# Similarity products as three f16 terms in 64-row tiles, bias shifts after the 14th similarity

## The chip, the cores and the metric

The kernel runs on the 8 cores of one Trainium2 chip. Each core works on one image of the batch, with the same program and no exchange between cores. The metric is the time of the slowest core in microseconds. Engine names in the rows: PE is TensorE's matmul, PEld its weight load, DVE is VectorE, ACT is ScalarE, POOL is GpSimd, SP is SyncE.

## The reference

The input x has shape (8, 56, 56, 64): 3136 tokens of 64 channels for each image. The work has three parts, and only the first is touched by the change:

```python
x = x + _L0_conv_ref(_gn(x), L0_conv_W)          # group norm, then the similarity stage
t = _to_tokens(x)
t = t + _L1_attn_ref(_ln_t(t), ...)              # ffn, attention, conv module, ffn
t = t + _L1_ffn_ref(_ln_t(t), ...)               # 16 experts, top 2

def _L0_conv_ref(x, W):
    t = jnp.einsum('bhwc,cd->bhwd', x, W).reshape(B, hw, C)
    xf = x.reshape(B, hw, C)
    inv_norm = jax.lax.rsqrt(jnp.maximum(jnp.sum(xf * xf, axis=-1, keepdims=True), EPS))
    xn = xf * inv_norm
    sim = jnp.einsum('bic,bjc->bij', xn, xn)     # 3136 x 3136 cosines
    sim = jnp.power(jax.nn.relu(sim), GAMMA)     # GAMMA = 2
    y = jnp.einsum('bij,bjc->bic', sim, t)
    return y.reshape(B, H, Wd, C)
```

## The kernel before

The program is a row of blocks with a barrier between them. The similarity stage is the second block.

**The block ahead of it** (lines 241 to 394) turns the image, does the group norm into G, and makes what the stage reads. T0 holds x @ W with keys on the partitions, 25 key tiles of 128 (KT); the "support" matmuls of line 284 make it. The normalized tokens are held as f16 high part and low part in XHL: `XHL[:, 0]` high, `XHL[:, 1]` low, 64 channels on partitions 0 to 63 and the same again on 64 to 127, 3136 tokens along. Last, VectorE makes XK from it (lines 388 and 389, in the memory of QB): high parts on partitions 0 to 63, low parts on 64 to 127.

**The stage** loops over NCH = 4 chunks of queries and, in each, over 25 key tiles: 100 steps n. A chunk has 392 queries of the first half of the image (h = 0) and 392 of the second (h = 1). For each n:

- `pe_sims` (line 407): for each h two matmuls of 392 columns over 128 rows, the key tile of XK against the high and then the low parts of the queries. Since XK has high above low, the two matmuls add up all four products high x high, low x high, high x low, low x low. The result for h is in PSUM bank 2s + h, s = n mod 3.
- ScalarE (line 532) takes the ReLU of both banks in one instruction into a slot of RL (5 slots; written PR in the rows, whose memory it is).
- VectorE (line 442) squares it into a slot of SM (5 slots, also PR in the rows).
- `pe_y` (line 426): two f32 matmuls, T0 against the squares, h = 0 into partitions 0 to 63 and h = 1 into 64 to 127 of bank 6 or 7; they add up over the 25 keys of a chunk. A f32 matmul shows as two matmul records. After each chunk VectorE adds the sum to X (line 435).

TensorE's order is written out: similarities n and n+1, then y of n-2 and n-1, and so on. Semaphores with credits hold the slots apart: a similarity waits for the ReLU of three steps before, a square for the y of five before.

**The bias shifts.** Biases behind the layer norms of the later parts are folded into other weights by tiny products. `small` has ten matmuls with one column each (line 456); `pe_shifts` has two wider ones, 256 and 128 columns (line 462). All write bank 7, which the y sums don't use in the first chunk. The ten stand one after each of the similarities n = 15 to 24, and the two after n = 24, the last of the first chunk. VectorE applies them behind the square of n = 24, in four small instructions (lines 468 to 472), and the first y of the second chunk waits for these. GpSimd prepares weights all through the stage's first half (lines 485 to 514): scaled centering tables, eleven diagonal tap matrices, then the f16 high and low parts of the expert weights (e_hi at line 500, e_lo at 501), then, once the shifts are there, more scalings (507 and on).

**A like piece elsewhere.** The expert part has f16 matmuls over 64 rows in the same three terms (line 1135): for each term, k = 0 reads partitions 0 to 63 and writes bank 2s, k = 1 reads 64 to 127 and writes bank 2s + 1, 448 columns each. f32 matmuls with 64 output partitions (line 1055) and single f16 ones (line 1091) stand between.

Of the kernel before, what the change touches and what calls it, by code (L numbers as in the profile page):

```python
# [13 lines left out]
ds = bass.ds  # L14


NCORES, SIDE, C = 8, 56, 64
T = SIDE * SIDE
HALF = T // 2
NCH = 4  # L20
CH = HALF // NCH
# [3 lines left out]
KT = (T + 127) // 128  # L25
# [24 lines left out]
def key0(j):  # L50
    return min(128 * j, T - 128)
# [22 lines left out]
def build(nc, x, tables, trig, iota, sel, params, dw, w_conv, w_f1u, w_f1d, w_f2u, w_f2d,  # L74
          wqk, wv, wo, w_pw1, w_pw2, w_gate, b_gate, w_e1, w_e2, w_e3, out):
    with ExitStack() as ctx:
        def sb(name, shape, dt=F32):
            return ctx.enter_context(nc.sbuf_tensor(name, shape, dt))

        def sem(name):  # L80
            return ctx.enter_context(nc.semaphore(name))
# [30 lines left out]
        XHL = sb("XHL", [128, 2, T], F16)  # L112
        OS = XHL[:, :, :].rearrange("p a t -> p (a t)").bitcast(F32)
        QB = sb("QB", [128, HEADS, T], F16)
# [3 lines left out]
        SQ = QB[:, 1, :].bitcast(F32)  # L118
        SD = QB[:, 2, :].bitcast(F32)
        RS = QB[:, 3, :].bitcast(F32)  # L120
        XK = QB[:, 0, :]
        hall = sb("hall", [128, T])
        hS, QP = hall[0:FEAT, :], hall[:, :].bitcast(F16).rearrange("p (e t) -> p e t", e=2)
        lone = sb("lone", [128, 2])
# [37 lines left out]
        ps = ctx.enter_context(nc.psum_tensor("ps", [128, 8, 512], F32))  # L162
# [6 lines left out]
        def isem(name):  # L169
            return sem(name)  # L170
# [3 lines left out]
            isem(n) for n in ("gn_stat", "gn_step", "gn_mean", "gn_var", "gn_sd", "gn_done")]  # L174
        gsq_ready, nrm_ready, nclip_ready, nsd_ready, ninv_ready, xn_ready = [
            isem(n) for n in ("gsq_ready", "nrm_ready", "nclip_ready", "nsd_ready", "ninv_ready", "xn_ready")]
        dup_ready, hi_ready, lo_ready, xk_ready = isem("dup_ready"), isem("hi_ready"), isem("lo_ready"), isem("xk_ready")
        t_ready, t_copied = isem("t_ready"), isem("t_copied")
        sim_ready, relu_ready, simsq_ready, y_part, y_added = [
            isem(n) for n in ("sim_ready", "relu_ready", "simsq_ready", "y_part", "y_added")]  # L180
# [34 lines left out]
        def tb(name):  # L215
            return tab[:, TAB[name], :]

        def pc(name, n=128):
            return par[0:n, PCOL[name]:PCOL[name] + 1]

        def hcol(c):
            return slice(c * CH, (c + 1) * CH)
# [18 lines left out]
        with nc.Block() as block:  # L241
# [8 lines left out]
            @block.sync  # L250
            def _(sp):
                for s, n in CREDITS:
                    sp.sem_inc(s, n)
                load_image(sp)
                for dst, src in loads:
                    sp.dma_start(dst, src).then_inc(weights_loaded, 16)
# [97 lines left out]
            @block.vector  # L354
            def _(dve):
                dve.memset(pc("eps5"), EPS).then_inc(eps_made, 1)
                dve.memset(pc("eps_sq"), EPS * EPS).then_inc(eps_made, 1)
                for c in range(NCH):
                    dve.wait_ge(x_copied, min(NB, ((c + 1) * CH + 4 * TOK - 1) // (4 * TOK)))
                    dve.bn_stats(st6[:, c, :], X[:, hcol(c)]).then_inc(gn_stat, 1)  # L360
                dve.wait_ge(gn_stat, NCH)
                dve.bn_aggr(gn[:, 0:2], st6[:, :, :]).then_inc(gn_step, 1)
                dve.wait_ge(gn_mean, 1)
                dve.tensor_copy(gn[:, 2:3], ps[:, 4, 0:1]).then_inc(gn_step, 1)
                dve.wait_ge(gn_step, 2)
                dve.tensor_tensor(gn[:, 3:4], gn[:, 0:1], gn[:, 2:3], ALU.subtract).then_inc(gn_step, 1)
                dve.wait_ge(gn_step, 3)
                dve.scalar_tensor_tensor(gn[:, 4:5], gn[:, 3:4], gn[:, 3:4], gn[:, 1:2], ALU.mult, ALU.add).then_inc(gn_step, 1)
                dve.wait_ge(gn_sd, 2)
                for c in range(NCH):  # L370
                    dve.tensor_scalar(G[:, hcol(c)], X[:, hcol(c)], gn[:, 2:3], gn[:, 6:7], ALU.subtract, ALU.mult).then_inc(gn_done, 1)
                for c in range(NCH):
                    dve.wait_ge(nrm_ready, c + 1)
                    dve.tensor_scalar(SQ[:, hcol(c)], ps[:, 4 + c, 0:CH], 1e-12, None, ALU.max).then_inc(nclip_ready, 1)
                for c in range(NCH):
                    dve.wait_ge(ninv_ready, c + 1)
                    dve.tensor_tensor(Z[:, hcol(c)], G[:, hcol(c)], RS[:, hcol(c)], ALU.mult).then_inc(xn_ready, 1)
                for u in range(2 * NCH):
                    c, h = u // 2, u % 2
                    cols = slice(HALF * h + CH * c, HALF * h + CH * (c + 1))  # L380
                    dve.wait_ge(hi_ready, u + 1)
                    dve.tensor_tensor(XHL[:, 1, cols], ps[:, 4 + u % 4, 0:CH], XHL[:, 0, cols], ALU.subtract).then_inc(lo_ready, 1)


                for h in range(2):
                    half = slice(HALF * h, HALF * (h + 1))
                    dve.wait_ge(lo_ready, 2 * NCH)
                    dve.tensor_copy(XK[0:64, half], XHL[0:64, 0, half]).then_inc(xk_ready, 1)
                    dve.tensor_copy(XK[64:128, half], XHL[64:128, 1, half]).then_inc(xk_ready, 1)

            @block.gpsimd
            def _(pool):
                pool.memset(T0[0:KDUP, KT - 1, :], 0.0).then_inc(t_copied, 1)
# [2 lines left out]
        with nc.Block() as block:  # L396
# [3 lines left out]
            def pe_sims(pe, n):  # L400

                i, j = divmod(n, KT)
                pe.wait_ge(relu_ready, n + 1)
                s = n % SIM_SLOTS
                for h in range(2):
                    for part in range(2):
                        mm = pe.matmul(ps[:, 2 * s + h, 0:CH], XK[:, key0(j):key0(j) + 128],  # L407
                                       XHL[:, part, ds(i * CH + HALF * h, CH)], start=(part == 0), stop=(part == 1))
                mm.then_inc(sim_ready, 1)
                if KT - len(small) <= n < KT:  # L410
                    pe_small_shift(pe, n - (KT - len(small)))
                if n == KT - 1:
                    pe_shifts(pe)

            def pe_y(pe, n):
# [12 lines left out]
                mm.then_inc(y_part, 1)  # L428

            ADD_AFTER = 2  # L430

            def dve_add(dve, i):
                dve.wait_ge(y_part, SQ_SLOTS + KT * (i + 1))
                xc = X[:, ds(i * CH, CH)]
                dve.tensor_tensor(xc, ps[:, 6 + i % 2, 0:CH], xc, ALU.add).then_inc(y_added, 1)

            def dve_square(dve, n):
                dve.wait_ge(relu_ready, SIM_SLOTS + n + 1)

                dve.wait_ge(y_part, n + 1)  # L440
                r = RL[:, n % RELU_SLOTS, :]
                dve.tensor_tensor(SM[:, n % NSM, :], r, r, ALU.mult).then_inc(simsq_ready, 1)  # L442
# [7 lines left out]
            small = bias_of + [(tb("center"), f"b_{n}") for n in CS]  # L450

            def pe_small_shift(pe, k):
                if k == 0:
                    pe.wait_ge(weights_loaded, 16 * len(loads))
                w, b_ = small[k]
                pe.matmul(ps[:, 7, k:k + 1], w, pc(b_), start=True, stop=True)

            def pe_shifts(pe):

                pe.wait_ge(shift_made, 2)  # L460
                for w, cols in zip(attention_weights, SHIFT_COLS):
                    mm = pe.matmul(ps[0:FEAT, 7, cols], shift[:, :], w[0:C], start=True, stop=True)
                mm.then_inc(bias_ready, 1)

            def dve_shifts(dve):
                dve.wait_ge(bias_ready, 1)
                first = PCOL["pw1_ba"]
                dve.tensor_tensor(par[:, first:first + NBIAS], ps[:, 7, 0:NBIAS], par[:, first:first + NBIAS], ALU.add).then_inc(shift_applied, 1)
                first = PCOL["cb_ffn1"]
                dve.tensor_copy(par[:, first:first + len(CS)], ps[:, 7, NBIAS:NBIAS + len(CS)]).then_inc(shift_applied, 1)  # L470
                for w, cols in zip(attention_weights, SHIFT_COLS):
                    dve.tensor_tensor(w, ps[0:FEAT, 7, cols], w, ALU.add).then_inc(shift_applied, 1)
# [43 lines left out]
            @block.tensor  # L516
            def _(pe):
                for n in range(0, NSIM + 2, 2):
                    if n < NSIM:
                        pe_sims(pe, n)  # L520
                        pe_sims(pe, n + 1)
                    if n >= 2:
                        pe_y(pe, n - 2)
                        pe_y(pe, n - 1)
# [10 lines left out]
            @block.vector  # L535
            def _(dve):
                for n in range(NSIM):
                    i, j = divmod(n, KT)
                    if i and j == ADD_AFTER + 1:
                        dve_add(dve, i - 1)  # L540
                    dve_square(dve, n)
                    if n == KT - 1:
                        dve_shifts(dve)
                dve_add(dve, NCH - 1)

# [1059 lines left out]
```

## Time and profile before

| | |
|---|---|
| time, median of 3 runs | 1026.86 us (1026.18 to 1028.16) |
| the profiled execution | 1027.23 us |
| span of its slowest core (core 6) | 1025.4 us |
| spans of the 8 cores | 1020.5 to 1025.4 us |
| mean granted clock of TensorE, by core | 0.967 to 0.974 |
| TensorE matmul busy | 936.2 us (91%) |
| TensorE weight load busy | 339.1 us (33%) |
| VectorE busy | 703.9 us (69%) |
| ScalarE busy | 670.1 us (65%) |
| GpSimd busy | 165.6 us (16%) |

The profile is of one execution, on its slowest core. Busy times of TensorE are those of pipelined matmuls: a matmul of 392 columns lasts about 330 ns in a record, and the next one begins before it ends. So the pace is read from the starts of groups of matmuls and not from their durations. A granted clock of 1.00 is 2.4 GHz, one of 0.50 is 1.2 GHz. The rest of the execution beside the span (1.8 us) lies before the first and after the last instruction.

### The profile page before, as it was taken

How to read it: one execution, taken by the hardware profiler on the slowest of the kernel's cores; microseconds unless marked ns; L12 is line 12 of the kernel's file. 1: busy time of each engine (PE TensorE's matmuls, PEld its weight loads, DVE VectorE, ACT ScalarE, POOL GpSimd, SP SyncE). 2: the span in 40 equal slices, each digit the busy share in tenths (PEclk: the TensorE clock that was granted, in tenths of full speed). 3: DMA queues.
4: the chain of work that ended last, by engine and by line, in shares of the span. 5: the costliest groups of instructions: out<-in, count | busy, mean ns of one | idle time of the engine just before them, and what ended most of it. 6: DMA issues, size and time to landing. Idle time of an engine off the chain costs nothing. (4 is left out here: it accounts for less than half of the span.)

```text
span 1025.4 us, 14423 instructions; the slowest of 8 cores (1020.5 to 1025.4 us)
## 1 busy us (share of the span) xinstructions
PE 936.2 (91%) x5460; PEld 339.1 (33%) x5460; DVE 703.9 (69%) x932; ACT 670.1 (65%) x1286; POOL 165.6 (16%) x125
## 2 busy tenths in 40 slices
PE   4999999898598999999999999999999498899998
PEld 3444444443333222222222222222245244233333
DVE  3776666427698898887887888830159826877775
ACT  3645555776356667777777787789874187555564
POOL 0577000006000000000000000000108201233443
PEclk9999999998789799999999999999999699999999
DMA  7000000001700000000000000000000000000000
GB/s 197 1 1 1 1 1 1 0 1 30 159 1 1 1 1 1 1 2 1 1 1 1 2 1 1 1 1 1 1 0 1 0 1 1 1 6 10 6 6 10
DMA packets 10373, 11.59 MB, mean 11 GB/s; under 512 B 7904, under 2 KB 8736, under 8 KB 10144
## 3 DMA queue, kind: packets, MB, share of 16 engines
q1 hardware_dynamic: 9632, 8.41, 3.6%
q0 software_dynamic: 384, 1.61, 0.7%
q8 instruction: 43, 0.70, 0.3%
q10 hardware_dynamic: 288, 0.66, 0.2%
q14 instruction: 26, 0.21, 0.1%
HBM read 5.05 MB, written 0.80 MB: 6 GB/s over the span
## 5 line engine op out<-in xcount | busy, mean ns | idle before, releaser
L978 ACT ACTIVATE PR<-ps 128x512 f32<-128x512 f32 (+2 forms) x700 | 337.6, 545 | 111.2 <-PE ps L941 107.9
L696 DVE TENSOR_REDUCE pmx<-ps 128x2 f32<-128x896 f32 x343 | 357.4, 1088 | 65.6 <-PE ps L684 60.5
L941 PE MATMUL ps<-QB,KB 98*128 98x512 f16 (+2 forms) x700 | 197.5, 365 | 18.0 <-DMA KB<-G 8.5
L913 PE MATMUL ps<-PR,V 128*32 128x512 f32 (+2 forms) x1400 | 169.7, 559 | 0.0
L442 DVE TENSOR_TENSOR PR<-PR 128x784 f32<-128x784 f32 x100 | 99.8, 1040 | 49.4 <-ACT PR L532 49.4
L941 PEld LDWEIGHTS ps<-QB,KB 98*128 98x128 f16 x700 | 56.8, 98 | 224.8 <-ACT PR L978 159.9
L532 ACT ACTIVATE PR<-ps 128x784 f32<-128x784 f32 x100 | 77.4, 822 | 72.1 <-PE ps L407 72.1
L684 PE MATMUL ps<-G,hall 64*128 64x448 f16 x560 | 91.9, 363 | 9.9 <-DVE pmx L696 9.7
L1185 ACT ACTIVATE PR<-ps 128x448 f32<-128x448 f32 x112 | 61.0, 546 | 50.4 <-PE ps L1135 49.5
L1216 DVE TENSOR_TENSOR PR<-PR,ps 128x448 f32<-128x448 f32 x112 | 69.2, 620 | 33.2 <-ACT PR L1185 33.2
L1459 POOL TENSOR_SCALAR X<-X,par 128x392 f32<-128x392 f32 x4 | 5.1, 1285 | 478.7 <-POOLq L887 478.7
L426 PE MATMUL ps<-PR,V 128*64 128x392 f32 x400 | 78.4, 512 | 2.2 <-DVE PR L442 2.1
L407 PE MATMUL ps<-XHL,QB 128*128 128x392 f16 x400 | 75.9, 331 | 0.9 <-PEq L241 0.9
L1135 PE MATMUL ps<-XHL,e_hi 64*128 64x448 f16 x448 | 71.8, 354 | 0.0
L1229 POOL TENSOR_TENSOR PR<-PR 128x448 f32<-128x448 f32 x48 | 54.6, 1138 | 103.2 <-DVE PR L1205 103.2
L1055 PE MATMUL ps<-PR,e 128*64 128x448 f32 x224 | 55.2, 571 | 4.9 <-DVE PR L1205 4.9
L407 PEld LDWEIGHTS ps<-XHL,QB 128*128 128x128 f16 x400 | 35.2, 99 | 51.3 <-ACT PR L532 28.8
L1135 PE MATMUL ps<-XHL,e_lo 64*128 64x448 f16 x224 | 49.8, 352 | 0.0
L992 DVE COPY XHL<-ps 128x512 f32<-128x512 f32 (+2 forms) x7 | 4.4, 622 | 59.8 <-PE ps L913 59.8
L913 PEld LDWEIGHTS ps<-PR,V 128*32 128x32 f32 x1400 | 28.0, 109 | 48.4 <-issue 27.8
L684 PEld LDWEIGHTS ps<-G,hall 64*128 64x128 f16 x560 | 22.2, 94 | 65.0 <-issue 36.5
L1422 DVE SCALAR_TENSOR_TENSOR G<-PR,dw_sb,G 128x1568 f32<-128x1568 f32 x12 | 40.9, 3411 | 0.4
(219 smaller groups left out, 953.2 us busy)
## 6 DMA issues: line engine op xcount, KB each, us to landing
QB<-Z SPq DMA_DIRECT2D x8, 196.0 KB, 6.5
KB<-G SPq DMA_DIRECT2D x8, 196.0 KB, 8.5
KB<-in_w_e SPq DMA_DIRECT2D x2, 512.0 KB, 7.8
xt<-in_x SPq DMA_DIRECT2D x2, 392.0 KB, 7.2
KB<-XHL POOLq DMA_DIRECT2D x4, 196.0 KB, 6.5
QB<-XHL POOLq DMA_DIRECT2D x4, 196.0 KB, 8.9
out<-V SPq DMA_DIRECT2D x7, 112.0 KB, 2.0
tab<-in_tables ACTq DMA_DIRECT2D x1, 576.0 KB, 4.2
```

What stands on the lines that cost most here:

```text
L407: mm = pe.matmul(ps[:, 2 * s + h, 0:CH], XK[:, key0(j):key0(j) + 128], XHL[:, part, ds(i * CH + HALF * h, CH)], start=(part == 0), stop=(p ...
L426: mm = pe.matmul(ps[64 * h:64 * h + 64, 6 + i % 2, 0:CH], T0[:, k, :], SM[:, n % NSM, CH * h:CH * (h + 1)], start=(k == 0), stop=(k == KT ...
L442: dve.tensor_tensor(SM[:, n % NSM, :], r, r, ALU.mult).then_inc(simsq_ready, 1)
L532: act.activation(RL[:, n % RELU_SLOTS, :].rearrange("p (h n) -> p h n", h=2), ps[:, 2 * s:2 * s + 2, 0:CH], ACT.Relu).then_inc(relu_ready, 1)
L684: mm = pe.matmul(ps[:, bank + e, 0:QC], q, k, start=True, stop=True)
L696: dve.tensor_reduce(pmx[:, 2 * n:2 * n + 2, kc:kc + 1], ps[:, 3 + 2 * (g % 2):5 + 2 * (g % 2), 0:QC], AX.X, ALU.max).then_inc(max_read[g % ...
L913: mm = pe.matmul(ps[32 * h:32 * h + 32, 7, 0:w], V[:, k, 32 * h:32 * h + 32], PR[:, k % PV_SLOTS, h, 0:w], start=(k == 0), stop=(k == KT - 1))
L941: pe.matmul(ps[:, score_bank(i, n), 0:AWIDTHS[i]], KB[0:MROW + 2, h, key0(j):key0(j) + 128], QB[0:MROW + 2, h, chunk(i)], start=True, stop ...
L978: act.activation(PR[:, j % PV_SLOTS, h, 0:AWIDTHS[i]], ps[:, score_bank(i, n), 0:AWIDTHS[i]], ACT.Exp).then_inc(exp_ready, 1)
L1135: mm = pe.matmul(ps[:, 2 * s + k, 0:QC], w[rows, e, :], XHL[rows, part, ds(i * QC, QC)], start=(n == 0), stop=(n == len(terms) - 1))
L1185: act.activation(SL[:, e % NH, :], ps[:, 2 * hidden_slot(i, e), 0:QC], ACT.Silu).then_inc(gsilu_ready, 1)
L1216: dve.tensor_tensor(HB[:, e % NH, :], SL[:, e % NH, :], ps[:, 2 * hidden_slot(i, e) + 1, 0:QC], ALU.mult).then_inc(hid_ready, 1)
```

## The change

`pe_sims` reads XHL for the keys too. For each n it issues six matmuls over 64 rows in place of four over 128: three terms (high keys x high queries, high x low, low x high), and in each term h = 0 from partitions 0 to 63 and h = 1 from partitions 64 to 127. The product low x low is not computed. XK, its four copies and its semaphore are gone. The ten small matmuls and the two wider ones all come right after the similarity n = 13, and VectorE applies them behind the square of n = 13.

```diff
@@ -118,7 +118,6 @@
         SQ = QB[:, 1, :].bitcast(F32)
         SD = QB[:, 2, :].bitcast(F32)
         RS = QB[:, 3, :].bitcast(F32)
-        XK = QB[:, 0, :]
         hall = sb("hall", [128, T])
         hS, QP = hall[0:FEAT, :], hall[:, :].bitcast(F16).rearrange("p (e t) -> p e t", e=2)
         lone = sb("lone", [128, 2])
...
@@ -381,13 +380,6 @@
                     dve.wait_ge(hi_ready, u + 1)
                     dve.tensor_tensor(XHL[:, 1, cols], ps[:, 4 + u % 4, 0:CH], XHL[:, 0, cols], ALU.subtract).then_inc(lo_ready, 1)
 
-
-                for h in range(2):
-                    half = slice(HALF * h, HALF * (h + 1))
-                    dve.wait_ge(lo_ready, 2 * NCH)
-                    dve.tensor_copy(XK[0:64, half], XHL[0:64, 0, half]).then_inc(xk_ready, 1)
-                    dve.tensor_copy(XK[64:128, half], XHL[64:128, 1, half]).then_inc(xk_ready, 1)
-
             @block.gpsimd
             def _(pool):
                 pool.memset(T0[0:KDUP, KT - 1, :], 0.0).then_inc(t_copied, 1)
@@ -402,14 +394,16 @@
                 i, j = divmod(n, KT)
                 pe.wait_ge(relu_ready, n + 1)
                 s = n % SIM_SLOTS
-                for h in range(2):
-                    for part in range(2):
-                        mm = pe.matmul(ps[:, 2 * s + h, 0:CH], XK[:, key0(j):key0(j) + 128],
-                                       XHL[:, part, ds(i * CH + HALF * h, CH)], start=(part == 0), stop=(part == 1))
+                terms = ((0, 0), (0, 1), (1, 0))
+                for t, (key_part, part) in enumerate(terms):
+                    for h in range(2):
+                        rows = slice(C * h, C * (h + 1))
+                        mm = pe.matmul(ps[:, 2 * s + h, 0:CH], XHL[rows, key_part, key0(j):key0(j) + 128],
+                                       XHL[rows, part, ds(i * CH + HALF * h, CH)], start=(t == 0), stop=(t == len(terms) - 1))
                 mm.then_inc(sim_ready, 1)
-                if KT - len(small) <= n < KT:
-                    pe_small_shift(pe, n - (KT - len(small)))
-                if n == KT - 1:
+                if n == SHIFT_AT:
+                    for k in range(len(small)):
+                        pe_small_shift(pe, k)
                     pe_shifts(pe)
 
             def pe_y(pe, n):
@@ -428,6 +422,7 @@
                 mm.then_inc(y_part, 1)
 
             ADD_AFTER = 2
+            SHIFT_AT = 13
 
             def dve_add(dve, i):
                 dve.wait_ge(y_part, SQ_SLOTS + KT * (i + 1))
@@ -539,7 +534,7 @@
                     if i and j == ADD_AFTER + 1:
                         dve_add(dve, i - 1)
                     dve_square(dve, n)
-                    if n == KT - 1:
+                    if n == SHIFT_AT:
                         dve_shifts(dve)
                 dve_add(dve, NCH - 1)
 
```

TensorE's order around the first 26 similarities, before. XHL,QB are the similarity products (QB is the memory of XK), PR,V the y products, par the small shifts.

```order
L407 MATMUL ps<-XHL,QB 128x392 x8
L426 MATMUL ps<-PR,V 64x392 x4
L407 MATMUL ps<-XHL,QB 128x392 x8
L456 MATMUL ps<-par,pw_sb 128x1
L426 MATMUL ps<-PR,V 64x392 x4
...
L407 MATMUL ps<-XHL,QB 128x392 x4
L456 MATMUL ps<-par,tab 128x1
L426 MATMUL ps<-PR,V 64x392 x4
L407 MATMUL ps<-XHL,QB 128x392 x4
L456 MATMUL ps<-par,tab 128x1
L462 MATMUL ps<-wqk_sb,shift 96x256
L462 MATMUL ps<-wv_sb,shift 96x128
L407 MATMUL ps<-XHL,QB 128x392 x4
L426 MATMUL ps<-PR,V 64x392 x4
```

Small shifts stand singly between the similarities, and four similarity matmuls belong to each n.

The same engine and place after the change.

```order
L401 MATMUL ps<-XHL 128x392 x12
L420 MATMUL ps<-PR,V 64x392 x4
L401 MATMUL ps<-XHL 128x392 x12
L451 MATMUL ps<-par,pw_sb 128x1 x2
L451 MATMUL ps<-par,f1u 128x1 x2
L451 MATMUL ps<-par,f2u 128x1 x2
L451 MATMUL ps<-par,tab 128x1 x4
L457 MATMUL ps<-wqk_sb,shift 96x256
L457 MATMUL ps<-wv_sb,shift 96x128
L420 MATMUL ps<-PR,V 64x392 x4
L401 MATMUL ps<-XHL 128x392 x12
```

A similarity has six matmuls, a pair twelve. The ten small shifts and the two wide ones now stand in a row, ahead of a y burst, and no shift comes later.

VectorE from the end of the block ahead to the first addition of y, before (QB in the copies is XK, PR the squares).

```order
L382 TENSOR_TENSOR XHL<-ps,XHL 128x392 x8
L388 COPY QB<-XHL 64x1568
L389 COPY QB<-XHL 64x1568
L388 COPY QB<-XHL 64x1568
L389 COPY QB<-XHL 64x1568
...
L442 TENSOR_TENSOR PR<-PR 128x784 x25
L468 TENSOR_TENSOR par<-ps,par 128x6
L470 COPY par<-ps 128x4
L472 TENSOR_TENSOR wqk_sb<-ps,wqk_sb 96x256
```

The copies end the block ahead, and the shifts come behind all 25 squares of the first chunk.

The same engine and places after the change.

```order
L381 TENSOR_TENSOR XHL<-ps,XHL 128x392 x8
...
L437 TENSOR_TENSOR PR<-PR 128x784 x14
L463 TENSOR_TENSOR par<-ps,par 128x6
L465 COPY par<-ps 128x4
L467 TENSOR_TENSOR wqk_sb<-ps,wqk_sb 96x256
L467 TENSOR_TENSOR wv_sb<-ps,wv_sb 96x128
L437 TENSOR_TENSOR PR<-PR 128x784 x14
L430 TENSOR_TENSOR X<-ps,X 128x392
```

The four copies are gone, and the shifts are applied after 14 squares instead of 25.

## Rows read from the trace of the kernel before

**Rows 1.** Timeline, 100 to 106 us: start, length, engine, line, operation, idle before.

```profile
100.81 1.11 PEld L407 LDWEIGHTS ps<-XHL,QB 128*128 128x128 f16 x8 [0.61 <-ACT PR L532]
100.82 1.50 PE L407 MATMUL ps<-XHL,QB 128*128 128x392 f16 x8
101.69 1.54 ACT L532 ACTIVATE PR<-ps 128x784 f32<-128x784 f32 x2 [1.36 <-PE ps L407]
...
102.25 1.54 PE L426 MATMUL ps<-PR,V 128*64 128x392 f32 x8
102.55 1.86 DVE L442 TENSOR_TENSOR PR<-PR 128x784 f32<-128x784 f32 x2 [1.04 <-ACT PR L532]
...
103.72 1.50 PE L407 MATMUL ps<-XHL,QB 128*128 128x392 f16 x8
```

**Rows 2.** Windows: busy of PE, PEld, DVE, ACT, POOL, clock, DMA.

```profile
16.00:18.00 2.00, 0.80 (x4) 0.75 (x4) 0.92 (x3) 0.86 (x3) 0.00 (x0) 1.00 1.05 242
115.00:125.00 10.00, 10.00 (x58) 4.16 (x55) 7.07 (x9) 4.73 (x7) 0.00 (x0) 1.00 0.00 0
```

**Rows 3.** Timeline of TensorE, experts, 930 to 936 us (weight load last).

```profile
932.43 0.55 PE L1135 MATMUL ps<-XHL,e_hi 64*128 64x448 f16 x4
...
933.01 0.35 PE L1091 MATMUL ps<-QB,sel 64*128 64x448 f16 x1
933.02 0.72 PE L1135 MATMUL ps<-XHL,e_hi 64*128 64x448 f16 x4
...
933.86 0.97 PE L1055 MATMUL ps<-PR,e 128*64 128x448 f32 x4
...
930.10 0.11 PEld L1135 LDWEIGHTS ps<-XHL,e_hi 64*128 64x128 f16 x4 [0.70 <-DVE PR L1216]
```

**Rows 4.** Line 1135: durations min/median/max ns, first and last start us.

```profile
L1135 PEld LDWEIGHTS ps<-XHL,e_hi x448: 92/94/148, 866.7 to 1016.2; 64*128 64x128 f16 x150
```

**Rows 5.** Timeline around the start and the end of the stage.

```profile
30.68 3.65 PE L284 MATMUL ps<-wconv_sb,G 128*128 128x64 f32 x32
...
33.80 0.57 DVE L389 COPY QB<-XHL 64x1568 f16<-64x1568 f16 x1
...
34.72 0.22 ACT L352 ACTIVATE V<-ps 64x64 f32<-64x64 f32 x1
35.21 0.17 POOL L485 MEMSET shift<- 64x96 f32 x1 [34.33 <-POOLq L241]
...
183.45 3.09 PE L426 MATMUL ps<-PR,V 128*64 128x392 f32 x16
```

**Rows 6.** Timeline, the bias shifts, 55 to 76 us.

```profile
55.37 0.36 PEld L456 LDWEIGHTS ps<-par,pw_sb 128*128 128x128 f32 x2
...
55.74 1.54 PE L426 MATMUL ps<-PR,V 128*64 128x392 f32 x8
...
58.89 1.54 PE L426 MATMUL ps<-PR,V 128*64 128x392 f32 x8
...
74.56 0.67 PE L462 MATMUL ps<-wqk_sb,shift 64*96 64x256 f32 x2
...
75.38 0.84 PE L407 MATMUL ps<-XHL,QB 128*128 128x392 f16 x4
```

**Rows 7.** Timeline beside GpSimd's e_lo, and the window that follows.

```profile
63.09 2.66 DVE L442 TENSOR_TENSOR PR<-PR 128x784 f32<-128x784 f32 x1
...
65.00 4.68 POOL L501 TENSOR_TENSOR e_lo<-KB,e_hi 128x2048 f16<-128x2048 f32 x1
65.67 4.84 DVE L442 TENSOR_TENSOR PR<-PR 128x784 f32<-128x784 f32 x1
...
70.56 2.82 PE L426 MATMUL ps<-PR,V 128*64 128x392 f32 x8 [2.15 <-DVE PR L442]
71.00:71.50 0.50, 0.50 (x4) 0.05 (x2) 0.50 (x2) 0.00 (x0) 0.47 (x1) 0.50 0.00 0
...
73.31 1.20 PE L407 MATMUL ps<-XHL,QB 128*128 128x392 f16 x4
```

More of the change, by code:

```diff
@@ L176, in build @@
             isem(n) for n in ("gsq_ready", "nrm_ready", "nclip_ready", "nsd_ready", "ninv_ready", "xn_ready")]
-        dup_ready, hi_ready, lo_ready, xk_ready = isem("dup_ready"), isem("hi_ready"), isem("lo_ready"), isem("xk_ready")
+        dup_ready, hi_ready, lo_ready = isem("dup_ready"), isem("hi_ready"), isem("lo_ready")
         t_ready, t_copied = isem("t_ready"), isem("t_copied")
```

## The prediction

> **What bounds the kernel now.** The page's shares first: TensorE is busy for 91% of the span, VectorE for 69%. A share says nothing of one stage, so then the timeline of a quiet stretch of this one, where it repeats itself; the reader is to see which engine has no gap. Its unit is a pair of key tiles n, n+1: eight similarity matmuls start at 100.82, the y burst of the pair before at 102.25, the next similarity burst at 103.72. So a pair takes 2.90 us: 1.43 us of similarities and 1.47 us of y, and TensorE has no gap. ScalarE needs 1.54 us of the 2.90 for its two ReLUs and VectorE 1.86 us for its two squares; VectorE's row says that it then stood 1.04 us waiting for the ReLU [rows 1]. The granted clock is 1.00 there and TensorE is busy in the whole stretch [rows 2]. TensorE is the bound, by 1.04 us a pair over VectorE. The stage has 50 pairs. It begins at 35.2 us and its last y ends at 183.45 + 3.09 = 186.5 us [rows 5], so it is 50 x 2.90 = 145 plus about 6 us that I account for below.
>
> **The products.** Each similarity was four matmuls over 128 rows; now it is six over 64 rows, in three couples. In a couple one matmul uses rows 0 to 63 and bank 2s, the other rows 64 to 127 and bank 2s+1. What that is worth depends on whether a couple runs side by side. The trace has the same code shape: the expert matmuls, three terms by two row halves, 448 columns, f16, 64*128 tiles. From 932.43 to 933.86 us TensorE did two such groups and one spread matmul, 13 matmuls of 448 columns, in 1.43 us; the first group of six alone took 0.59 us until the next started [rows 3]. At 2.4 GHz (granted clock 1.00) 448 columns are 0.187 us, so 13 in a line would be 2.43 us, and seven in a line are 1.31 us. So the couples do overlap in full: seven slots (three, one, three) and 0.12 us around them. The similarity burst of before gives the same: eight slots of 392 columns (0.163 us) are 1.31 us, and again 0.12 us to the 1.43. Seven slots of 448 and eight of 392 are both 3136 columns, and both bursts stand between f32 bursts in 128*64 tiles, so entering and leaving the row tiles costs no more than entering and leaving full rows. After the change the burst has six slots: 6 x 0.163 + 0.12 = 1.10 us. The pair falls from 2.90 to 2.57 us, still above VectorE's 1.86. 50 x 0.327 = **-16.3 us**. The weight loads rise from 400 (eight a pair) to 600, each 0.094 us in this shape [rows 4], but those of a couple overlap: four begin and end within 0.11 us [rows 3].
>
> On that overlap the row first: eight matmuls over all 128 rows ran at one per 0.163 us, though each needed a weight load of about 0.1 us into the rows that the matmul ahead of it was using [rows 1]; the loads were hidden. The Trainium skill, "TensorE: Matmul & The Clock Gate", section "Part 3: Packing small matmuls — row/col tiling", says that a weight load overlaps a running matmul only where the two are in different row groups. By that rule each lane would pay every load, in both kernels; by the rows none is paid. I go by the rows, and keep what the rule would do as a rival.
>
> **The copies into XK.** Four VectorE copies go, and the tile with them. The last ends at 33.80 + 0.57 = 34.37 us, but ScalarE's last copy of T0 ends at 34.72 + 0.22 = 34.94 us and the stage's first instruction runs at 35.21 us [rows 5]. The copies were covered with 0.57 us to spare: 0. ScalarE's copy waits for TensorE's support matmuls, which don't move.
>
> **The bias shifts.** Ten one-column f32 matmuls stood one after each of the similarities 15 to 24, and the two wide ones after the 25th; now all twelve stand after the 14th. Before, two small ones stretched a pair from 2.90 to 58.89 - 55.74 = 3.15 us, 0.125 us each, 1.25 us for ten. The two wide ones took 75.38 - 74.56 = 0.82 us [rows 6]. In a row the small ones have nothing to hide their weight loads behind. The nearest row is the run of 16 support matmuls, also f32 with 128*128 weights: 32 instructions, 3.65 us less the last one's own time of some 0.29, over 31 steps: 0.108 us each, 0.217 us a matmul [rows 5]. Ten are 2.2 us. The bounds are 1.25 us (as before) and 3.6 us (no load hidden at all, 0.36 us for the two loads of one small matmul as they stand alone [rows 6]); I take 2.2, since that row is a run of the same loads. The block is then 3.0 us where 2.07 us were spent: **+0.9 us**. Its waits are no issue: POOL's memset of `shift` waits for the same weights and ran at 35.21 us [rows 5]; the block comes near 51 us. VectorE, behind its 14th square, will wait some 0.8 us for the block and spend 0.75 us on its four adds; the y burst and the next similarities (2.5 us) cover that. POOL is busy with the expert weights until 65.00 + 4.68 = 69.7 us [rows 7] and its wait for the shifts is then already met, so its scaling of weights starts up to 4 us sooner; nothing in the stage waits for it.
>
> **The stall at 63 to 74 us.** This is most of the 6 us. POOL casts and subtracts the expert weights (e_lo takes 4.68 us), and two squares beside it last 2.66 and 4.84 us instead of 0.93: VectorE loses 1.73 + 3.91 = 5.6 us. TensorE then stands 2.15 us for a square, and the clock is at its lower level after (0.50, so 1.2 GHz): the y burst lasts 73.31 - 70.56 = 2.75 us instead of 1.47, and the next similarity with its small matmul some 0.4 us more [rows 7]. Together 3.9 us. The POOL work doesn't change and is in absolute time, but the cover shrinks. Today a square of n is done 1.65 us ahead of its y (102.55 + 0.95 against 105.15, one pair after 102.25). With the shorter pair, ReLU starts 0.16 us sooner in the burst and the y burst 0.66 us sooner, so the lead is 1.15 us: 0.5 us less. And the two pairs that pass in the stall give VectorE 0.33 us less idle time each to catch up. **+1.2 us**; bounds 0 (the cast meets another phase of the pair) and 2.5 us (the whole of 7.5 us at 0.33 in 2.57 lost, with 1.5 us of catching up).
>
> **Fill and drain.** The first y waits for the first squares, not for TensorE, and those come only 0.16 us sooner (one slot less), where two bursts would gain 0.65 us: +0.5 us; the last y likewise +0.1. **+0.6 us.**
>
> Sum: -16.3 + 0.9 + 1.2 + 0.6 = **-13.6 us**. The profiled execution took 1027.2 us (span 1025.4), 0.4 above the median of 1026.9. From it 1013.6, from the median 1013.3; I say 1013.5 us. Nothing behind 186.5 us changes but its moment.
>
> **Rivals.**
> (a) A lane of 64 rows can't load the next term's weights while it still multiplies, so each term pays its load. A load of 0.094 us [rows 4] and a matmul of 0.163 us, three times, make 0.77 us a similarity against 0.65: +0.12 us x 100 = 12 us slower, plus 2 us of block and ends: 1041 us. It decides as soon as a lane's step takes more than 0.218 us (0.653 / 3). Against it stands the expert group of six in 0.59 us, 0.197 us a step with 448 columns. 3%. (The rule of the skill named above would make it so.)
> (b) The tiles don't overlap: six slots, 0.98 us a similarity, +33 us, 1060 us; the change then doesn't do what it says. Against it the same rows. 2%.
> (c) The loads go out one by one: six of 0.094 us are 0.564 us a similarity, and at 448 columns (0.560) one could not see it in a lone group of the experts. The gain is 0.089 us x 100 = 8.9 us, less about 2: 1020 us. Against it: four loads in 0.11 us, and the burst of 13, which at 13 x 0.094 + 0.12 would have been 1.34 us and not 1.43. 7%.
> (d) The block of shifts lowers the clock: a gap of 2.15 us was followed by the lower level once [rows 7], and here are 2.2 us in which the array does almost nothing. Against: from 16 to 18 us TensorE was busy for 0.80 us of two, and the granted clock stayed 1.00 [rows 2]. Priced by the rows of the stall, 1.7 to 2 us: 1015.4 us. 18%.
> (e) The stall doesn't grow, or TensorE's gap stays short enough for the clock to hold: 2 us better, 1011.5 us. 12%.
>
> **How the numbers follow.** My own case has 58%, within 2 us of 1013.5 (block -1 to +1.4, stall -1.2 to +1.3). With (d) and (e) inside, 1010.5 to 1018 holds 8 in 10 and more; (c) is outside above, and clock falls in later stages, moved in phase, may add a microsecond either way. A measurement of this kernel can tell 0.2%, 2 us, from no change. Cases (a) and (b) make slower 0.05; same gets 0.02, for (c) with a lot lost besides; faster 0.93.
>
> **What would show it.** Similarity bursts of twelve matmuls whose starts lie 1.10 us ahead of the y burst, 2.57 us a pair; a couple's two starts together; the last y near 173 us instead of 186.5. A 3.0 us stretch after the 14th similarity. Squares still 1.86 us a pair with 0.7 us idle ahead. A gap of 3.4 us before a y burst around 65 to 72 us. Pairs of 2.7 us would speak for (c), above 2.9 for (a); a clock of 0.50 behind the block for (d). The forecast is wrong if the couples' starts lie a slot apart.

## The result and the profile after

The changed kernel takes 1017.3 us (median of 4 runs, 1015.7 to 1018.5) against 1027.5 us before (1026.2 to 1028.7): a ratio of 0.990, interval 0.988 to 0.992, 10 us faster. The forecast was 1013.5 us, a gain of 13.5 us. Direction and order of size were right, and the time lies in the range; a quarter of the gain is missing.

The profiled execution took 1015.69 us, its slowest core was core 1. For what follows I take the stage's own time, from the start of its first similarity matmul to the start of the last addition to X (line 435, 430 after). In the trace before it is 151.2 to 151.3 us on seven cores and 149.9 on core 0, the one core whose clock did not fall behind the casts. After the change it is 140.5 us on cores 0 to 2 and 140.9 to 141.2 on the others. On core 1 it went from 151.34 to 140.46 us, 10.9 less, and what follows the stage took as long as before (839.2 us from the start of the last addition to the end of the span, both times). So the change in time lies in this stage.

The page's costliest groups and the timeline of a quiet stretch, after the change:

```profile
L437 DVE TENSOR_TENSOR PR<-PR 128x784 f32<-128x784 f32 x100 | 98.8, 1030 | 40.0 <-ACT PR L527 40.0
...
L401 PE MATMUL ps<-XHL 64*128 64x392 f16 x600 | 60.3, 336 | 0.9 <-PEq L240 0.9
...
90.47 1.17 PE L401 MATMUL ps<-XHL 64*128 64x392 f16 x12
91.57 1.54 PE L420 MATMUL ps<-PR,V 128*64 128x392 f32 x8
93.04 1.17 PE L401 MATMUL ps<-XHL 64*128 64x392 f16 x12
...
92.04 1.86 DVE L437 TENSOR_TENSOR PR<-PR 128x784 f32<-128x784 f32 x2 [0.71 <-ACT PR L527]
```

These answer to [rows 1]. Twelve similarity matmuls start 1.10 us ahead of the y burst, and a pair takes 93.04 - 90.47 = 2.57 us; both are the forecast's numbers to the hundredth. The busy time of the similarities fell from 75.9 to 60.3 us, by 15.6. VectorE still needs 1.86 us a pair and idles 0.71 us where it idled 1.04.

The copies into XK were free, as forecast. At the start of the stage, after the change (compare [rows 5]), ScalarE's last copy of T0 is still the last thing ahead of it: it ends at 33.75 us and the stage starts at 34.06, 0.31 us later, as before (34.94 and 35.25).

```profile
33.53 0.22 ACT L351 ACTIVATE V<-ps 64x64 f32<-64x64 f32 x1
34.02 0.17 POOL L480 MEMSET shift<- 64x96 f32 x1 [33.14 <-POOLq L240]
...
34.06 0.67 PE L401 MATMUL ps<-XHL 64*128 64x392 f16 x6 [0.92 <-PEq L240]
```

Where the gain is missing shows in TensorE's timeline around the block of shifts and the GpSimd casts, on the same core:

```profile
48.66 1.17 PE L401 MATMUL ps<-XHL 64*128 64x392 f16 x12
49.76 0.61 PE L451 MATMUL ps<-par,pw_sb 128*128 128x1 f32 x4
...
51.12 1.26 PE L451 MATMUL ps<-par,tab 128*128 128x1 f32 x8
52.31 1.16 PE L457 MATMUL ps<-wqk_sb,shift 64*96 64x256 f32 x2
...
53.83 2.88 PE L420 MATMUL ps<-PR,V 128*64 128x392 f32 x8
56.64 2.11 PE L401 MATMUL ps<-XHL 64*128 64x392 f16 x12
58.68 1.54 PE L420 MATMUL ps<-PR,V 128*64 128x392 f32 x8
...
59.39 4.68 POOL L496 TENSOR_TENSOR e_lo<-KB,e_hi 128x2048 f16<-128x2048 f32 x1
...
60.06 4.84 DVE L437 TENSOR_TENSOR PR<-PR 128x784 f32<-128x784 f32 x1
...
64.95 1.16 PE L420 MATMUL ps<-PR,V 128*64 128x392 f32 x4 [2.82 <-DVE PR L437]
```

The block stands from 49.76 to 53.83 us, 4.07 us and not 3.0. From 51.8 us on it ran at the lower clock, which by half of these 2.0 us accounts for the difference. Behind it the y burst takes 56.64 - 53.83 = 2.81 us instead of 1.47, and the similarities 2.04 instead of 1.10. That is the lower clock: the windows below have, behind length and busy times, the granted clock ahead of the two DMA numbers.

```profile
51.00:51.50 0.50, 0.50 (x7) 0.50 (x6) 0.50 (x2) 0.00 (x0) 0.50 (x1) 1.00 0.00 0
...
52.00:52.50 0.50, 0.50 (x3) 0.48 (x4) 0.10 (x1) 0.00 (x0) 0.48 (x1) 0.50 0.00 0
...
58.00:58.50 0.50, 0.50 (x6) 0.08 (x2) 0.00 (x0) 0.50 (x1) 0.50 (x1) 0.50 0.00 0
58.50:59.00 0.50, 0.50 (x4) 0.20 (x4) 0.30 (x1) 0.37 (x2) 0.50 (x1) 0.91 0.00 0
...
48.00:60.00 12.00, 12.00 (x70) 6.03 (x66) 5.45 (x9) 3.53 (x5) 11.00 (x12) 0.72 0.01 2
60.00:72.00 12.00, 9.18 (x60) 3.19 (x60) 9.55 (x7) 4.55 (x6) 11.48 (x7) 0.86 0.00 0
```

The reader is to see that TensorE counts as busy for all 12.00 us of the first long window, and the clock fell all the same, in the middle of the one-column matmuls. It came back at about 58.6 us. A mean of 0.72 over 12 us is a fall of some 6.8 us at half the clock, 3.4 us lost; the second fall, behind the gap of 2.82 us, lasts some 3.4 us and loses 1.7 (0.14 x 12). The clock fell at the block on all eight cores, 2.0 to 3.1 us after its start: cores 0 to 2 have 0.72 and then 0.86 in these windows, cores 3 to 7 have 0.86 and then 0.72. Before, it fell once in this part, on seven cores, for 3.4 us, which is 1.7 us lost.

### The profile page after: what moved, and what is told of

Same layout as the page of the kernel before. It is cut to its first block and busy times, and to the rows that moved or that the text cites. A ratio compares the mean times of both kernels' runs of the same rounds, so it can differ in the third digit from the quotient of the medians.

```text
span 1013.7 us, 14819 instructions; the slowest of 8 cores (1009.9 to 1013.7 us)
## 1 busy us (share of the span) xinstructions
PE 925.0 (91%) x5660; PEld 329.5 (33%) x5660; DVE 700.9 (69%) x928; ACT 669.6 (66%) x1286; POOL 162.5 (16%) x125
## 5 line engine op out<-in xcount | busy, mean ns | idle before, releaser
L401 PE MATMUL ps<-XHL 64*128 64x392 f16 x600 | 60.3, 336 | 0.9 <-PEq L240 0.9
L401 PEld LDWEIGHTS ps<-XHL 64*128 64x128 f16 x600 | 25.8, 96 | 46.0 <-ACT PR L527 27.8
```

The lines of the kernel that those rows point to most:

```text
L401: mm = pe.matmul(ps[:, 2 * s + h, 0:CH], XHL[rows, key_part, key0(j):key0(j) + 128], XHL[rows, part, ds(i * CH + HALF * h, CH)], start=(t ...
```

## The experiments

All ratios are to the kernel before, with 95% intervals. The stage's own time is given beside them, since it repeats to 0.1 us over the cores of a run wherever the clock does the same on them, while whole runs scatter by 0.2%.

**The products alone** (shifts back in their old place).

```diff
-                if n == SHIFT_AT:
-                    for k in range(len(small)):
-                        pe_small_shift(pe, k)
+                if SHIFT_AT - len(small) < n <= SHIFT_AT:
+                    pe_small_shift(pe, n - SHIFT_AT + len(small) - 1)
+                if n == SHIFT_AT:
                     pe_shifts(pe)
-            SHIFT_AT = 13
+            SHIFT_AT = 24
```

> The three products in 64-row tiles as in the changed kernel; the bias shifts stay where they were (one small matmul after each of similarities 15 to 24, the wide ones after the 25th). Theory C (the clock): the forecast lost 3 us because the block of ten small matmuls lowers TensorE's clock from about 52 to 58 us on every core; without the block the pairs still take 2.57 us and the granted clock stays 1.00 from 48 to 60 us, so the gain is 16.3 less 1.2 to 2 (longer stall) less 0.6 (fill) = about 14 us, ratio 0.986 to 0.987. Rival S (the stall): what is missing comes from the thinner cover beside GpSimd's casts and would be there without the block: gain about 10 us, ratio 0.990.

Measured: 0.991 (0.989 to 0.993), stage 139.3 to 139.4 us. The clock stayed at 1.00 from 48 to 60 us, as theory C said, but the gain did not come: 12.0 us of stage and not 14. So theory C was right on the clock and missed the number. Rival S had the number but not the reason: the gap before y was 2.14 us, no longer than before. That does not yet clear the thinner cover, since the pairs beside the casts were not short here, as the next rows show. The timeline has a term that neither theory had:

```profile
57.11 1.54 PE L420 MATMUL ps<-PR,V 128*64 128x392 f32 x8
58.58 0.67 PE L401 MATMUL ps<-XHL 64*128 64x392 f16 x6
59.18 0.38 PE L451 MATMUL ps<-par,f1u 128*128 128x1 f32 x2
59.49 0.67 PE L401 MATMUL ps<-XHL 64*128 64x392 f16 x6
60.09 0.38 PE L451 MATMUL ps<-par,f2u 128*128 128x1 f32 x2
60.41 0.88 PE L420 MATMUL ps<-PR,V 128*64 128x392 f32 x4
```

A pair with two small matmuls takes 60.41 - 57.11 = 3.30 us against 2.57 without: 0.365 us each on average, where before, between bursts that also used all 128 rows, it was 0.125 [rows 6]. Ten cost 3.65 us, 2.4 more than before. (The first of them stands alone in its pair, between similarities and y, and adds only 0.31 us; so one between two similarity bursts adds 0.42.) And the clock was at its lower level from 71.1 to 78.0 us, twice as long as before the change (1.7 us more lost). -16.3 + 2.4 + 1.7 + 0.5 for the fill is -11.7, against -12.0 measured.

**The block alone** (the products of before).

```diff
-                if KT - len(small) <= n < KT:
-                    pe_small_shift(pe, n - (KT - len(small)))
-                if n == KT - 1:
+                if n == SHIFT_AT:
+                    for k in range(len(small)):
+                        pe_small_shift(pe, k)
                     pe_shifts(pe)
...
-                    if n == KT - 1:
+                    if n == SHIFT_AT:
                         dve_shifts(dve)
```

> The products of before (XK, four matmuls over 128 rows, pairs of 2.90 us); all twelve shift matmuls stand in a row after the 14th similarity. Theory C: slower by 0.9 us for the longer block and by 1.7 to 3.4 us for the clock that falls behind it: +3 to +4 us, ratio 1.003 to 1.004, granted clock 0.50 for some us from about 53 us. Rival S: +1 us or less, ratio 1.000 to 1.001, clock 1.00 behind the block.

Measured: 1.002 (1.001 to 1.0035), slower, between the two theories. The cores of one run told more than the mean. Core 6 kept its full clock throughout and took 151.5 us for the stage. Cores 1, 2 and 7 fell once, behind the casts, and took 152.8. Core 0 fell behind the block and again behind the casts, and took 154.5, so the fall at the block costs 1.7 us. Three of the eight cores (0, 3 and 5) fell there. The same instructions on core 0 (first two rows) and core 6 (last two):

```profile
54.35 2.39 PE L426 MATMUL ps<-PR,V 128*64 128x392 f32 x8
54.00:58.00 4.00, 4.00 (x16) 1.37 (x15) 0.76 (x4) 0.00 (x0) 3.48 (x6) 0.61 0.00 0
...
55.60 1.54 PE L426 MATMUL ps<-PR,V 128*64 128x392 f32 x8
54.00:58.00 4.00, 4.00 (x26) 2.40 (x26) 1.57 (x5) 0.06 (x1) 3.62 (x5) 1.00 0.00 0
```

So the block can bring the fall behind pairs of 2.90 us too, but does not always; behind pairs of 2.57 us it came on every core. On core 6 the block itself (from the end of a burst of 1.43 us to the y burst) took 2.94 us at full clock, the forecast's 3.0. Core 6 also shows the casts' gap at 2.98 us, where it was 2.15. Two things differ there: the pairs beside the casts have lost their small matmuls (2.90 us instead of 3.15), and the casts meet another moment of the pair. This run does not separate them.

**The shifts spread, but early** (as the first experiment, with SHIFT_AT = 13 kept).

> The changed kernel, but with the ten small shift matmuls one after each of similarities 4 to 13 (counting from 0); the two wide ones after the 14th as in the changed kernel. So the shifts are ready at the same similarity, without a row of ten. Theory C: no fall of the clock between 48 and 60 us, about 14 us faster than before, ratio 0.986 to 0.987, as e1. If it is the early place of the shifts and not their being in a row that costs (GpSimd's later scalings then follow its casts at once and meet VectorE while it catches up), it stays at 0.989 to 0.990.

Measured: 0.990 (0.987 to 0.993), stage 139.1 to 139.5 us. No clock fall at the shifts (1.00 from 48 to 60 us on all cores), but again 0.365 us for each small matmul. The gaps before y were 0.63 and 2.77 us. So the row of ten brings the clock fall, and the early place alone does not (a row in the late place was not run). Spreading them gives most of it back, since each one then costs more. The terms add up: -16.3 + 2.4 for the small matmuls + 1.25 for the longer gaps + 0.6 for fill and drain = -12.1 us, as measured.

**Four terms in 64-row tiles.**

```diff
-                terms = ((0, 0), (0, 1), (1, 0))
+                terms = ((0, 0), (0, 1), (1, 0), (1, 1))
```

(with the shifts as in the first experiment)

> Products in 64-row tiles but with four terms (low x low too, eight matmuls a similarity in four couples); shifts where they were before. If a couple costs one slot of 0.163 us and nothing else, pairs take eight slots and 0.12 us, 2.90 us again: ratio 0.999 to 1.001, and the whole gain is the dropped fourth term. If couples had a cost of their own (weight loads one by one: 0.188 us a couple), pairs would be 3.10 us and the kernel 10 us slower, 1.010.

Measured: 0.9996 (0.998 to 1.001), stage 151.5 us on every core.

```profile
100.59 1.50 PE L401 MATMUL ps<-XHL 64*128 64x392 f16 x16
102.02 1.54 PE L420 MATMUL ps<-PR,V 128*64 128x392 f32 x8
103.49 1.50 PE L401 MATMUL ps<-XHL 64*128 64x392 f16 x16
```

Sixteen matmuls in 1.43 us and a pair in 2.90 us, exactly as eight matmuls over 128 rows [rows 1]. A couple of 64-row matmuls costs one slot and nothing more, with twice the weight loads. The whole gain in the pairs is the dropped term. It is these pairs that show it; that the whole stage also came out at its old length is luck: the small matmuls cost 2.4 us more, the gap at the casts was 1.6 us instead of 2.15, and no core's clock fell behind it (1.7 us).

**GpSimd's casts in pieces** (the changed kernel, block and all).

```diff
-                step(pool.tensor_copy(e_hi[:, :, :], stage))
-                step(pool.tensor_tensor(e_lo[:, :, :], stage, e_hi[:, :, :], ALU.subtract))
+                for q in range(0, EXPERTS, 2):
+                    part = slice(q, q + 2)
+                    step(pool.tensor_copy(e_hi[:, part, :], stage[:, part, :]))
+                    step(pool.tensor_tensor(e_lo[:, part, :], stage[:, part, :], e_hi[:, part, :], ALU.subtract))
```

> The changed kernel with its block of shifts, but GpSimd makes e_hi and e_lo two experts at a time (eight pieces of 256 elements each, in place of one of 2048). The stage's time here is from the first similarity to the last addition of y: 151.3 us before, 140.5 to 141.2 after the change. Theory L: a square stands still because one long GpSimd instruction holds what VectorE needs, and TensorE's gap of 2.8 to 4.4 us and the clock fall behind it come from that. In pieces the squares slip between: no gap above 0.5 us, stage 50 x 2.57 + 3 (block) + 1.7 to 3.4 (clock behind the block) + 1.2 = 134.6 to 136.3 us, kernel ratio about 0.985. Rival: VectorE loses the same 5.6 us in small parts, it has only 0.7 us idle a pair, and TensorE waits for it as long in all: stage 140 us, ratio 0.990.

Measured: 0.986 (0.984 to 0.988), stage 134.2 us on six cores and 135.8 on two, no gap beside the casts. Theory L holds with its numbers. The two cores with 135.8 are those with a clock of 0.72 from 48 to 60 us, the six have 0.86: 3.4 and 1.7 us lost by the clock, and the stages differ by 1.6. From 60 to 80 us the clock was 1.00 on every core.

**The shifts two by two, always between a similarity burst and a y burst.**

```diff
-                if n == SHIFT_AT:
-                    for k in range(len(small)):
-                        pe_small_shift(pe, k)
+                if n % 2 and SHIFT_AT - len(small) < n <= SHIFT_AT:
+                    for k in range(2):
+                        pe_small_shift(pe, n - SHIFT_AT + len(small) - 2 + k)
+                if n == SHIFT_AT:
                     pe_shifts(pe)
```

> The changed kernel with whole casts, the ten small shift matmuls two by two behind the similarities 5, 7, 9, 11 and 13 (that is, always between a similarity burst and a y burst), the wide ones after the 14th. Theory: a small matmul between two bursts in row tiles costs 0.36 us (seen when they stood one by one), one between a row-tile burst and a y burst costs its weight loads, 0.22 us; and no stretch is idle enough for the clock to fall. So 2.2 to 2.6 us for ten, clock 1.00 from 48 to 60 us, stage 137.5 to 139 us, ratio 0.987 to 0.989. Rival: they cost 0.36 us there too, stage 139.3 us as in the run with the early spread.

Measured: 0.988 (0.986 to 0.990), stage 136.9 us on five cores and 138.1 on the three where the clock fell behind the casts' gap; none fell at the shifts.

```profile
40.27 1.54 PE L421 MATMUL ps<-PR,V 128*64 128x392 f32 x8
41.74 1.17 PE L401 MATMUL ps<-XHL 64*128 64x392 f16 x12
42.84 0.61 PE L452 MATMUL ps<-par,f1u 128*128 128x1 f32 x4
43.38 1.54 PE L421 MATMUL ps<-PR,V 128*64 128x392 f32 x8
```

A pair with two of them takes 3.11 us: 0.27 us each, 2.7 us for ten, a little over the forecast of 2.2 to 2.6 but well under 3.65. The same five pairs as in the early spread, with the same matmuls, so it is their neighbours that price them.

The run also shows the casts beside short pairs at a clock that had not fallen. Its two gaps before y:

```profile
62.74 0.88 PE L421 MATMUL ps<-PR,V 128*64 128x392 f32 x4 [0.65 <-DVE PR L438]
...
67.50 1.76 PE L421 MATMUL ps<-PR,V 128*64 128x392 f32 x8 [2.78 <-DVE PR L438]
```

Together they are 3.4 us, as in the early spread.

**Both** (two by two, casts in pieces).

> Both: small shift matmuls two by two, and GpSimd's e_hi and e_lo in eight pieces each. If the terms add (pairs of 2.57 us, shifts 3.2 us, fill and drain 1.2 us, nothing else), the stage takes 133 us, with the clock at 1.00 all through, 18 us less than before: ratio 0.982. If the pieces only spread VectorE's loss: 138 us, ratio 0.987.

Measured: 1009.2 us (median of 4), 0.984 (0.9825 to 0.986), stage 132.9 us on all eight cores, against 133 expected. The clock is at 1.00 from 48 to 80 us on all of them. This is the fastest version of those run, 16 to 17 us below the kernel before and about 6 us below the changed one by the two ratios. A square beside a piece, and GpSimd's pieces:

```profile
66.96 2.06 DVE L438 TENSOR_TENSOR PR<-PR 128x784 f32<-128x784 f32 x2 [0.51 <-ACT PR L530]
...
67.05 1.14 POOL L498 CAST e_hi<-KB 128x256 f16<-128x256 f32 x1
68.27 1.28 POOL L499 TENSOR_TENSOR e_lo<-KB,e_hi 128x256 f16<-128x256 f32 x1
```

Two squares take 2.06 us instead of 1.86, and VectorE still has 0.51 us idle; two pieces go through in each pair. The price is paid by GpSimd: its two casts take 20.1 us from first to last piece (59.7 to 79.8 us) where they took 7.0 in two long instructions (62.65 to 69.68 before). Nothing in the stage waits for them.

**The casts in pieces in the kernel before** (the same edit as above, nothing else).

> The kernel before with e_hi and e_lo in eight pieces each, nothing else. Theory L: TensorE's gap of 2.15 us goes and the clock doesn't fall behind it (1.7 us on seven of eight cores): stage 147.5 us against 151.3, ratio 0.996. Rival (the loss is only spread): 151 us, 1.000.

Measured: 0.997 (0.996 to 0.998), stage 147.5 us on every core, as theory L had it: 3.9 us less, of which the gap is 2.15 and the clock behind it 1.7. On core 0, whose clock had not fallen before, it is 2.4 us less. TensorE's window, where before it was busy 17.85 of these 20 us at a clock of 0.91:

```profile
60.00:80.00 20.00, 20.00 (x121) 9.90 (x121) 14.12 (x17) 10.32 (x14) 18.41 (x22) 1.00 0.00 1
```

## Why the prediction was right, and where it was not

- **The products, -16.3 us: right.** 2.57 us a pair, read at many places, and the run with four terms shows that nothing else hides in the couples. Rivals (a), (b) and (c) are out: pairs of 2.57 us leave no room for paid or serial weight loads. The Trainium skill, "TensorE: Matmul & The Clock Gate", section "Part 3: Packing small matmuls — row/col tiling", says that a weight load overlaps running matmuls only when its row group is another. Here sixteen loads, eight in each half of the rows, were all hidden beside sixteen matmuls in 1.43 us, so the measurement decides against it.
- **The XK copies, 0: right**, by the last copy of T0.
- **The bias shifts, +0.9 us: the block's length was right, the clock was not.** The row took 2.94 us at full clock in the run with the block alone, and 4.07 - 1.0 us in the changed kernel, against 3.0 forecast. But the step took the clock for unchanged and put its fall among the rivals, as (d), with 18%. It came on all eight cores. The price given there, 1.7 to 2 us, holds for cores 3 to 7 of the changed kernel (1.7); cores 0 to 2, the slowest core among them, lost 3.4 us.

  The argument against (d) rested on a figure that was wrong: the granted clock of 1.00 from 16 to 18 us, with TensorE busy for 0.80 us of two [rows 2]. The matmuls themselves show the lower level. The same support matmuls in the trace before, from the end of that window and six microseconds later:

```profile
17.71 1.51 PE L284 MATMUL ps<-wconv_sb,G 128*128 128x64 f32 x6 [1.20 <-DVE G L371]
...
23.63 1.90 PE L284 MATMUL ps<-wconv_sb,G 128*128 128x64 f32 x16
```

  Without the last one's own time (0.42 and 0.28 us) that is 0.218 us from start to start, and then 0.108. The trace's record of the clock begins at 22.9 us on this core, and a window without a record reads 1.00. So a stretch of little TensorE work had been read as one at full clock, and it gave no reason to hold (d) for unlikely.
- **The stall at the casts, +1.2 us: right where the clock had not fallen ahead of it, off in the changed kernel.** In the early spread and the shifts two by two the gaps are 3.4 us in all instead of 2.15, +1.25. A square is done 1.15 us ahead of its y there as in the changed kernel (92.04 + 0.95 against 91.57 + 2.57 = 94.14), as forecast. Over all runs with whole casts, the longer the pair beside them, the shorter the gap: pairs of 2.57, 2.90, 3.15, 3.30 and 3.63 us had gaps of 3.4, 3.0, 2.15, 2.14 and 1.6 us. That speaks for the cover, though the moment of the pair moved as well. In the changed kernel the low clock came in between: on core 1 the gap was 2.82 us, +0.7; on cores 3 to 7 it was 0.5 and 3.9 us in two parts, +2.2. The later clock fall was again there, and on these cores twice as long, though 2.0 us of it passed in the gap and cost nothing beyond it.

  The forecast also took the GpSimd work to be fixed in absolute time. In fact e_hi began 23.4 us into the stage on core 1 instead of 27.4: GpSimd's eleven tap matrices (dwdiag) took 10.2 us, where they took 14.1 in the run with the products alone. Behind the block VectorE stood idle for 4.0 us, and GpSimd, it seems, went ahead in that time.
- **Fill and drain, +0.6 us: right as far as seen.** The first y came 36.66 - 34.06 = 2.60 us into the stage and not 2.74: +0.5.
- **The sum on core 1**: -16.3 + 0.9 + 0.7 + 0.6 + the clock's (3.4 + 1.7 - 1.7 = 3.4) = -10.7 us, against -10.9 measured. So the missing 3 us are the clock behind the block, less half a microsecond by which the stall was priced too high on this core. On cores 3 to 7 it is -16.3 + 0.9 + 2.2 + 0.6 + 2.4 (the clock's 1.7 + 3.4 - 1.0 in the gap - 1.7) = -10.2 us, against -10.0 to -10.4. The clock's part is shown by the experiments that take it away: two by two, with the casts in pieces, the stage is at 132.9 us, and the block with the same pieces at 134.2 to 135.8.

What the forecast also did not have is that the small matmuls would cost 0.365 us each if left where they were. In the early spread that is 3.65 us; a row of ten with its clock fall costs 2.1 + 1.7 to 3.4 = 3.8 to 5.5 us. Moving them into a row was thus worth nothing by itself.

Why the clock fell at the block on all eight cores behind pairs of 2.57 us and on three behind pairs of 2.90, and why a fall lasts sometimes 3.4 and sometimes 6.8 us, stays open. It differed between cores that ran the same program.

## What to carry to other kernels

When a contraction of 64 is doubled up to fill 128 rows and one of the products is not needed, two 64-row matmuls in separate row halves and banks cost one slot here: count slots of columns, not instructions. A tiny matmul has the price of its neighbours' tiling, so put it where the tiling changes anyway, and few at a time, since behind a row of them the clock fell although the record calls TensorE busy. A long GpSimd instruction beside VectorE work with two inputs in SBUF is worth cutting into pieces that fit VectorE's idle time, as long as nothing waits for GpSimd: it gave 3.9 us in the kernel before and 4.7 to 6.9 in the changed one. And before an argument rests on a clock of 1.00, look at the spacing of the matmuls in the same stretch.

## What the runs showed of the hardware that I had not expected

- The granted clock fell from 1.00 to 0.50 in a stretch in which TensorE was recorded busy for 12.00 of 12 us, within ten one-column f32 matmuls (core 1 of the changed kernel). Two such matmuls at a time never did it (16 cores' traces in two runs).
- A one-column f32 matmul over 128 rows cost 0.125 us between bursts over 128 rows, 0.31 us singly between a burst in 64-row tiles and a y burst (128 rows, 64 output columns of weights), 0.42 us between two bursts in 64-row tiles, 0.27 us each as two between a 64-row burst and a y burst, and 0.21 us in a row of ten at full clock ((2.94 - 0.82) / 10).
- GpSimd's e_lo in one instruction held one square for 4.84 us. In eight pieces the same work cost two squares 0.20 us a pair (2.06 against 1.86) in the fastest version and 0.48 (2.34) in the run with the block, and TensorE nothing. The Trainium skill, "SBUF — State Buffer", section "Who interferes with whom", says that the port pair which VectorE and GpSimd share is an exclusive lock, and that a VectorE instruction with two SBUF inputs contends with a GpSimd instruction that reads SBUF. The square reads its input twice, and the trace agrees: a long hold beside one long instruction (4.84 us against 0.97), in the changed kernel until 0.83 us after its end (64.90 against 64.07), and short ones beside pieces. An addition to X, whose other input lies in PSUM, took 0.56 us beside such a piece (74.08 us on core 3 of the fastest version, the piece from 73.41 to 74.69), as long as it takes with no GpSimd work beside it (0.56 us at 186.59 before).
- Ahead of the clock's first record a window reads 1.00 here, though the matmuls were at the lower level: at 17.7 us the support matmuls stood 0.218 us apart, at 23.6 us 0.108.
